# Cross-attention and quantized feed-forward: the score maxima handled once a pair instead of once a batch, scores eight units ahead

### What is the reference?

```python
def reference(x, ctx, ...):
    x = x + xattn(layernorm(x), ctx, Wq, bq, Wk, bk, Wv, bv, Wo, bo)
    x = x + ffn(layernorm(x), w1, w2, w3)
    return x

def xattn(x, c, ...):
    q, k, v = heads(proj(x, Wq, bq)), heads(proj(c, Wk, bk)), heads(proj(c, Wv, bv))
    q, k = rotary(q), rotary(k)
    p = softmax(einsum('bhtc,bhsc->bhts', q, k) / sqrt(8))
    return proj(merge(einsum('bhts,bhsc->bhtc', p, v)), Wo, bo)

def bitlinear(x, w):     # ffn: bitlinear(silu(bitlinear(x, w1)) * bitlinear(x, w3), w2)
    return einsum('bsd,hd->bsh', act_quant(x), weight_quant(w))
```

### What does the change do?

`AHEAD` is 8 instead of 4, so the first scores of pair i+2 begin at unit 8 of step i. The maxima of both batches of a pair are split together (units 8, 9, 10), turned together (unit 11), copied together (unit 12), and stored in one transfer; two loads bring them into `qx`, and the second scores wait for both at unit 0. All of it stands once in SyncE's order, ahead of the stores of the reciprocals and of the parts; before, the second batch's stood behind these. The values are projected at unit 14 instead of 10 and copied at 15. `mx` gets one slot for each of three pairs.

```diff
--- before.py
+++ after.py
@@ -25,7 +25,7 @@
 ROWS = 2 * HC * TERMS
 MROWS = 4
 SLOTS = 3
-AHEAD = 4
+AHEAD = 8
 QC = 32
 HROWS = QC // 2
 DEN = 2 * HEADS * T // P
@@ -42,20 +42,20 @@
 
 
 AT_QK = 0
-AT_MAX_TURNED = (8, 15)
-AT_V, AT_WO = 10, 13
+AT_MAX_TURNED = 11
+AT_V, AT_WO = 14, 13
 AT_PV = (8, 11, 13, 15)
 AT_PV_LATE = (2, 3, 5, 6)
 AT_BIAS = 2
 AT_XN, AT_XN2 = 11, 6
 AT_O_COPY = (0, 6)
-AT_MAX_ROWS = (8, 15)
-AT_V_COPY = 10
+AT_MAX_ROWS = 12
+AT_V_COPY = 15
 AT_STATS, AT_STATS2 = (0, 1), (1, 1)
 AT_ABSMAX2 = (8, 9, 11)
 AT_QUANT = 15
 AT_SWAP = 3
-AT_MAX_SPLIT = ((4, 5, 6), (12, 13, 14))
+AT_MAX_SPLIT = (8, 9, 10)
 AT_RDEN, AT_X1 = 11, 14
 
 FIRST_STEP, LOOP_FROM, LOOPS, LAST_STEP = -4, 3, 3, PAIRS + 2
@@ -165,7 +165,7 @@
         qx = sb("qx", [P, SLOTS, 2, HP, T], BF16)
         kx = sb("kx", [P, SLOTS, 2, HP, 2, T], BF16)
         vx = sb("vx", [P, SLOTS, ST, 2, HP, 2, QC])
-        mx = sb("mx", [P, 2, 2 * HP, 2])
+        mx = sb("mx", [P, SLOTS, 2, 2 * HP, 2])
         m_rest = sb("m_rest", [P, 2, 2 * HP, 2])
         m_parts = sb("m_parts", [P, 2, 2 * HP, 2, 2], BF16)
         m_rows = sb("m_rows", [HP * MROWS, 2, T], BF16)
@@ -178,7 +178,7 @@
 
         q_scr = nc.dram_tensor("q_scr", (SLOTS, 2, HP, 2, HC, TERMS, T), BF16, kind="Internal").ap()
         k_scr = nc.dram_tensor("k_scr", (SLOTS, 2, HP, 2, HC, TERMS, T), BF16, kind="Internal").ap()
-        m_scr = nc.dram_tensor("m_scr", (2, HP, MROWS, T), BF16, kind="Internal").ap()
+        m_scr = nc.dram_tensor("m_scr", (HP, MROWS, 2, T), BF16, kind="Internal").ap()
         r_scr = nc.dram_tensor("r_scr", (HEADS, 2 * T), F32, kind="Internal").ap()
 
         psum = ctx.enter_context(nc.psum_tensor("psum", [P, 8, 512], F32))
@@ -198,7 +198,7 @@
         S = {n: sem(n) for n in names}
         qkx_loaded = [sem(f"qkx_loaded{s}") for s in range(SLOTS)]
         ctx_loaded = [sem(f"ctx_loaded{s}") for s in range(SLOTS)]
-        m_loaded = [sem(f"m_loaded{b}") for b in range(2)]
+        m_loaded = sem("m_loaded")
 
 
         f_bn = sb("f_bn", [P, 6])
@@ -254,14 +254,15 @@
                          ).then_inc(S["ones_loaded"], 16)
 
 
-            def store_maxima(pair, b):
-                sp.wait_ge(S["mt_copied"], 2 * pair + b + 1)
-                sp.dma_start(m_scr[b].rearrange("h r t -> (h r) t"), m_rows[:, b, :]).then_inc(S["m_stored"], 16)
-
-            def load_maxima(pair, slot, b):
-                sp.wait_ge(S["m_stored"], 16 * (2 * pair + b + 1))
-                sp.dma_start(qx[ROWS:ROWS + MROWS, slot, b, :, :],
-                             m_scr[b].rearrange("h r t -> r h t")).then_inc(m_loaded[b], 16)
+            def store_maxima(pair):
+                sp.wait_ge(S["mt_copied"], pair + 1)
+                sp.dma_start(m_scr.rearrange("h r b t -> (h r) b t"), m_rows[:, :, :]).then_inc(S["m_stored"], 16)
+
+            def load_maxima(pair, slot):
+                sp.wait_ge(S["m_stored"], 16 * (pair + 1))
+                for b in range(2):
+                    sp.dma_start(qx[ROWS:ROWS + MROWS, slot, b, :, :],
+                                 m_scr[:, :, b].rearrange("h r t -> r h t")).then_inc(m_loaded, 16)
 
             def step(i, s, q):
                 if live(i + 4) and not at(i, -4, -3):
@@ -296,9 +297,8 @@
                     sp.dma_start(den_cols[:, :], o_raw[HC:P:HROWS, (s - 1) % SLOTS].rearrange("r b t -> r (b t)")
                                  ).then_inc(S["den_gathered"], 16)
                 if live(i + 1):
-                    store_maxima(i + 1, 0)
-                if live(i + 1):
-                    load_maxima(i + 1, (s + 1) % SLOTS, 0)
+                    store_maxima(i + 1)
+                    load_maxima(i + 1, (s + 1) % SLOTS)
                 if live(i - 1):
                     sp.wait_ge(S["rden_done"], i)
                     sp.dma_start(r_scr.rearrange("h (k n) -> (h k) n", n=DEN), rden_cols[:, :]
@@ -314,9 +314,6 @@
                         sp.dma_start(k_rows[:, j:j + n, :],
                                      parts[:, s, part:part + 1, T:2 * T].broadcast_to([P, n, T])
                                      ).then_inc(S["parts_stored"], 16)
-                if live(i + 1):
-                    store_maxima(i + 1, 1)
-                    load_maxima(i + 1, (s + 1) % SLOTS, 1)
 
             def ffn(i, slot):
                 if live(i - 3):
@@ -482,10 +479,10 @@
                         for k, bias in ((0, bq_col), (1, bk_col)):
                             nc.scalar.activation(qk_lin[:, T * k:T * k + T], psum[:, QB, T * k:T * k + T], ACT.Identity,
                                                  bias=bias[:, :]).then_inc(S["qk_biased"], 1)
-                    if u in AT_MAX_ROWS and live(i + 1):
-                        b = AT_MAX_ROWS.index(u)
-                        act.wait_ge(S["mt_ready"], 2 * (i + 1) + b + 1)
-                        nc.scalar.copy(m_rows[:, b, :], misc_bf[0:HP * MROWS, 0:T]).then_inc(S["mt_copied"], 1)
+                    if u == AT_MAX_ROWS and live(i + 1):
+                        act.wait_ge(S["mt_ready"], i + 2)
+                        nc.scalar.copy(m_rows[:].rearrange("r b t -> r (b t)"), misc_bf[0:HP * MROWS, 0:2 * T]
+                                       ).then_inc(S["mt_copied"], 1)
                     if u == AT_V_COPY and live(i + 2):
                         if at(i, -2):
                             act.wait_ge(S["vx_ready"], 1)
@@ -554,12 +551,13 @@
                 if group == 2 * ST - 1:
                     last.then_inc(S["pv_done"], 1)
 
-            def transpose_maxima(pair, b):
-                pe.wait_ge(S["max_split"], 2 * pair + b + 1)
-                for k in range(ST):
-                    last = nc.tensor.transpose(misc_bf[0:HP * MROWS, P * k:P * k + P],
-                                               m_parts[:, b, HP * k:HP * k + HP].rearrange("p h r e -> p (h r e)"),
-                                               ident[:, :])
+            def transpose_maxima(pair):
+                pe.wait_ge(S["max_split"], pair + 1)
+                for b in range(2):
+                    for k in range(ST):
+                        last = nc.tensor.transpose(misc_bf[0:HP * MROWS, T * b + P * k:T * b + P * k + P],
+                                                   m_parts[:, b, HP * k:HP * k + HP].rearrange("p h r e -> p (h r e)"),
+                                                   ident[:, :])
                 last.then_inc(S["mt_ready"], 1)
 
             def step(i, s, q):
@@ -577,8 +575,8 @@
                     if live(i):
 
                         n = UNITS * i + u
-                        if u % 8 == 0:
-                            pe.wait_ge(m_loaded[b], 16 * (i + 1))
+                        if u == 0:
+                            pe.wait_ge(m_loaded, 32 * (i + 1))
                         if positive(n - 1):
                             pe.wait_ge(S["exp_done"], n - 1)
                         for k in range(ST):
@@ -613,23 +611,16 @@
                         mm(psum[:, QB, 0:T], wq_bd[:, :], xn[:, s, :], start=True, stop=True)
                         mm(psum[:, QB, T:2 * T], wk_bd[:, :], ctx_t[:, s, :], start=True, stop=True
                            ).then_inc(S["qk_ready"], 1)
-                    if u == AT_MAX_TURNED[0] and live(i + 1):
-                        if positive(i + 1):
-                            pe.wait_ge(S["mt_copied"], 2 * (i + 1))
+                    if u == AT_MAX_TURNED and live(i + 1):
                         pe.wait_ge(S["v_copied"], 2 * (i + 2))
-                        transpose_maxima(i + 1, 0)
+                        transpose_maxima(i + 1)
                     if u == AT_V and live(i + 2):
                         if live(i + 1):
-                            pe.wait_ge(S["mt_copied"], 2 * (i + 1) + 1)
+                            pe.wait_ge(S["mt_copied"], i + 2)
                         for k in range(ST):
                             last = mm(psum[:, MB, P * k:P * k + P], ctx_t[:, (s + 2) % SLOTS, P * k:P * k + P],
                                       wv_bd[:, :], start=True, stop=True)
                         last.then_inc(S["v_ready"], 1)
-                    if u == AT_MAX_TURNED[1] and live(i + 1):
-                        if live(i + 2):
-                            pe.wait_ge(S["v_copied"], 2 * (i + 3))
-                        pe.wait_ge(S["mt_copied"], 2 * (i + 1) + 1)
-                        transpose_maxima(i + 1, 1)
                     if u == AT_WO and live(i - 2):
                         if live(i + 3):
                             pe.wait_ge(S["qk_biased"], 2 * (i + 4))
@@ -718,7 +709,7 @@
                     if live(i + d):
                         b, hp, k = v // 8, v % HP, (v // HP) % ST
                         dve.wait_ge(S["s1_ready"], UNITS * (i + d) + v + 1)
-                        nc.vector.tensor_reduce(mx[:, b, HP * k + hp, :],
+                        nc.vector.tensor_reduce(mx[:, (s + d) % SLOTS, b, HP * k + hp, :],
```

(22 more changed lines are left out.)

### What did one profiled run look like?

How to read it: one execution, slowest core, us unless ns; L and a number is a source line. 1 busy time by engine, 2 the same in 40 slices (tenths; PEclk the granted TensorE clock), 3 DMA queues, 4 the chain that set the end, 5 groups by cost and what they waited for, 6 DMA issues and landing times. The chain is left out here.

```text
span 384.5 us, 8405 instructions
## 1 busy us (share of the span) xinstructions
PE 305.4 (79%) x2404; PEld 145.1 (38%) x2404; DVE 312.4 (81%) x717; ACT 231.2 (60%) x499; POOL 217.7 (57%) x287
## 2 busy tenths in 40 slices
PE   2046687899989888898888989897979871799984
PEld 1032243354433443343343444343424330465552
DVE  4257979998899999999999999997859226689991
ACT  2110165687677676767767776775847862477761
POOL 6939947556585574858556585854112225255551
PEclk9999589999999999999999999999989997689995
DMA  8982652436356363535646363544611110001111
GB/s 282 270 193 85 138 139 85 100 88 129 102 114 163 92 161 95 126 108 106 161 92 151 102 126 109 106 132 98 137 36 34 34 31 29 2 28 54 41 44 55
DMA packets 68461, 40.13 MB, mean 104 GB/s; under 512 B 8372, under 2 KB 65748, under 8 KB 68436
## 3 DMA queue, kind: packets, MB, share of 16 engines
q1 hardware_dynamic: 66196, 37.21, 39.0%
q10 hardware_dynamic: 2240, 2.62, 2.7%
HBM read 24.35 MB, written 15.20 MB: 103 GB/s over the span
## 5 line engine op out<-in xcount | busy, mean ns | idle before, releaser
L721 DVE TENSOR_REDUCE mx<-psum 128x2 f32<-128x512 f32 x256 | 168.9, 678 | 15.5 <-PE psum L598 14.5
L453 ACT ACTIVATE probs<-psum 128x512 f32<-128x512 f32 x256 | 143.3, 597 | 48.3 <-PE psum L585 47.9
L598 PE MATMUL psum<-kx,qx 96*128 96x512 bf16 x256 | 100.6, 399 | 10.3 <-DMA kx<-k_scr 5.8
L585 PE MATMUL psum<-qx,kx 100*128 100x256 bf16 x512 | 99.1, 277 | 3.0 <-ACT probs L453 1.5
L551 PE MATMUL psum<-probs,vx 128*32 128x256 f32 x1024 | 81.6, 393 | 0.7 <-ACT o_raw L460 0.7
L585 PEld LDWEIGHTS psum<-qx,kx 100*128 100x128 bf16 x512 | 39.0, 98 | 63.6 <-ACT probs L453 27.7
L390 POOL TENSOR_TENSOR o_norm<-o_raw,r_den 128x512 f32<-128x512 f32 x16 | 20.3, 1270 | 33.2 <-DMA r_den<-r_scr 33.1
L551 PEld LDWEIGHTS psum<-probs,vx 128*32 128x32 f32 x1024 | 20.5, 108 | 39.2 <-issue 36.9
L598 PEld LDWEIGHTS psum<-kx,qx 96*128 96x128 bf16 x256 | 25.2, 99 | 23.7 <-DVE mx L721 12.1
L488 ACT COPY m_rows<-psum 16x256 bf16<-16x256 bf16 x32 | 11.6, 361 | 37.2 <-PE psum L560 37.2
L346 POOL TENSOR_SCALAR var_eps<-mean_var 128x1 f32<-128x1 f32 x16 | 3.1, 191 | 54.5 <-DVE mean_var L733 34.0
(11 more groups left out here) (80 smaller groups left out, 459.5 us busy)
## 6 DMA issues: line engine op xcount, KB each, us to landing
qx<-q_scr SPq DMA_DIRECT2D x16, 384.0 KB, 4.4
kx<-k_scr SPq DMA_DIRECT2D x32, 192.0 KB, 5.1
r_den<-r_scr SPq DMA_DIRECT2D x16, 256.0 KB
q_scr<-parts SPq DMA_DIRECT2D x16, 192.0 KB, 2.1
k_scr<-parts SPq DMA_DIRECT2D x16, 192.0 KB, 2.2
ctx_t<-in_ctx SPq DMA_DIRECT2D x16, 128.0 KB, 2.1
q_scr<-parts SPq DMA_DIRECT2D x16, 128.0 KB, 2.1
k_scr<-parts SPq DMA_DIRECT2D x16, 128.0 KB, 2.1
```

The lines of the kernel that those rows point to most:

```text
L453: nc.scalar.activation(probs[:, (2 * s + b) % SLOTS, hp, e].rearrange("p k t -> p (k t)"), psum[:, S2 + u % 2, :], ACT.Exp, scale=float(HC ...
L585: last = mm(psum[:, S2 + u % 2, T * k:T * k + T], kx[0:ROWS + MROWS, s, b, hp, e, P * k:P * k + P], qx[0:ROWS + MROWS, s, b, hp, :], start ...
L598: mm(psum[:, S1 + (s + d + v) % 3, :], qx[0:ROWS, slot, b1, hp1, P * k1:P * k1 + P], kx[0:ROWS, slot, b1, hp1].rearrange("r e t -> r (e t) ...
L721: nc.vector.tensor_reduce(mx[:, b, HP * k + hp, :], psum[:, S1 + (s + d + v) % 3, :].rearrange("p (e t) -> p e t", e=2), axis=AX.X, op=ALU ...
```

### How fast was the old version?

| | before |
|---|---|
| median of 3 runs | 385.05 us (384.97 to 387.04) |
| profiled execution: span | 384.5 us |
| PE busy | 305.4 us (79%) |
| DVE busy | 312.4 us (81%) |
| ACT busy | 231.2 us (60%) |
| POOL busy | 217.7 us (57%) |

### Did it help?

Slower: a run takes 13.8% more time than it did.

The changed kernel takes 440.8 us (median of 4 runs, 434.9 to 441.6), the kernel before 385.0 us. The ratio is 1.138, with a 95% interval from 1.129 to 1.147: slower by 14%.

What follows compares the result with a forecast made beforehand. No engine alone was taken to set the pace: a loop through kx, the maxima and SyncE's stores takes 19.6 us a step against 16.7, over some 11 steps 31 us more, so 416 us, range 395 to 432.

Steps and rivals of the forecast that it cites:

- TensorE's part of the loop: From kx landed to the maxima's copy: unit 8 scores and reduce 1.1 us, three split units 2.4, unit 12 work 2.2.
- What is added is waiting, and VectorE is relieved: Attention loop: one of two split sets leaves VectorE, about 1.5 us a step; the change adds waiting for kx.
- The split instruction of 575 ns: First split instruction on VectorE, taken as 256 numbers; with similar ones behind it, about 1.5 us a step saved.
- kx is three microseconds late at unit 8: First scores at unit 8: TensorE is there at 190.52 us, kx at about 193.8, where unit 12 had just been served.
- A loop of 19.6 us a turn: Kx, unit 8 scores, split, maxima's store and load, parts' stores, next kx: 19.6 us a step against 16.7.
- The terms of transfers: Loop's transfers: maxima's store to load 1.4 us, queue 1.1, six part stores 3.1, landing and loads' issue 2.7, kx 5.6.
- Some 11 of the steps: Attention loop of 16 steps: the longer turn acts in some 11, not the first and last; 31 us more.
- The way out, 363 us if kx lands early enough: If SyncE, freed of its second maxima wait, gets kx loaded early enough, VectorE's 1.5 us over 15 steps give 363 us at best.

### Why was the prediction right in its mechanism and wrong in its size?

The main cause of the 56 us is that the first scores of the next pair now need kx, the loaded keys, at unit 8, while that load hangs, through SyncE's order, on the maxima that are taken at units 8 to 12. With the need of kx at unit 8 taken away, and all else of the change kept, the kernel took 390.0 us against 385 before; with the maxima moved to ScalarE's queue, so that SyncE's stores of the parts (the split queries and keys, from which kx is loaded) no longer wait for them, it took 415.2 us instead of 440.8. The prediction had this loop and fell 24.8 us short, by two steps of its sum: it timed TensorE's part of the loop at a full clock (5.7 us; mostly 7.1 to 7.4 were measured), and it put the loss outside 11 steps at nothing (12 steps wait 2 us or more, and 9.6 us are lost outside them).

- **What is added is waiting, and VectorE is relieved.** Right for VectorE: it is busy 288.4 us instead of 312.4, 1.5 us a step as forecast, and idles 96.5 us before its reduces instead of 15.5. (The split instruction of 575 ns, which the prediction takes for 256 numbers, is by its row 128x16, 2048 numbers.) None of it shows in the time, not even with the need of kx at unit 8 taken away: steps 3 to 11 took 16.88 us there and 16.78 before. For TensorE it is not waits alone: the same 2404 matmuls keep it busy 333.5 us instead of 305.4, at a mean clock of 0.874 instead of 0.949.
- **kx is three microseconds late at unit 8.** Right: the waits are 2.0 to 3.2 us in each of the steps 2 to 11 and 4.1 and 4.7 us in steps 12 and 13. Step 0 waits 0.9 us and step 1 not at all.
- **A loop of 19.6 us a turn.** The loop was right, link by link, and its 11 turns, from the wait for kx in step 2 to that in step 13, take 20.6 us on average. The terms of transfers held, in the turn from 202.10 to 223.05 us: 1.43 us from the maxima's store to their load (1.4), 3.1 us for the six stores (3.1), 8.1 us from there to the kx that is waited for (8.3). This is the failed step: the mis-sized terms are the three that run on TensorE and what follows it, from kx to the maxima's store. They were put at 5.7 us; 7.4 us were measured where the clock fell (202.10 to 209.46), and 5.6 us in the one turn where it stayed (141.48 to 147.04), which took 19.15 us in all. The prediction took TensorE's speed from a kernel that kept it busy. In 10 of the 11 turns the granted clock fell from the level of 2.4 GHz to that of 1.2 GHz at the wait for kx or within the 6 us behind it, and in 7 of them it was low (0.50 to 0.54) over all these 6 us. Filling the wait with matmuls that do nothing brought the clock back to 1.00 (200 to 260 us) and the time from 440.8 to 432.1 us. In the last two turns SyncE also issued the kx loads only 3.2 and 3.8 us behind the stores, against 1.7 to 1.9 before; no run shows why.
- **"Some 11 of the steps", 2.9 us each, and nothing elsewhere.** The other failed step. Of the 54.2 us between the profiled executions, the 12 steps from 2 to 13 lose 44.6 us, 3.7 each (90.96 to 339.00 us against 83.17 to 286.59); 7.8 us are lost ahead of them and 1.8 behind. Of the 24.8 us by which the forecast fell short, some 10 are thus the size of a step, 4 the twelfth step, nearly 10 what is lost outside the 12, and 1.6 the difference between the medians and the profiled executions. Of the 7.8 us ahead of step 2, 4.4 were lost also without the early need of kx, so they belong to the rest of the change; which part of it was not tried.
- **The way out, 363 us if kx lands early enough.** It does not, and it would not have been 363: without the early need of kx the kernel took 390.0 us.

Scores 8 units ahead, on their own in the kernel before, cost 15 to 24 us (407.0 us in the middle), and all of the change but the early need 5 us. The two halves are worse together, 56 us: the earlier need of kx by itself leaves a pair's way from projection to first scores, 26 us, too little room (a step and 7.5 us), and the pair's maxima ahead of the parts in SyncE's order lengthen that way to 30.6 us (192.47 to 223.05). To put the parts' stores first instead was no cure: 463.2 us, because the maxima then wait for parts that come from the projection of the same step.

The Trainium skill (TensorE: Matmul & The Clock Gate, Why this matters for your kernels) warns of gaps between bursts of matmuls, which put the clock back to half rate. The trace agrees in kind, with waits for kx mostly shorter than the gaps that the page names: 2.0 to 3.2 us in steps 2 to 11, and a mean granted clock of 0.83 from 200 to 260 us.

What stays open: how much of the 26 us that ScalarE's queue gave back is cut down by the maxima's slower way there (25.9 us of waits for them instead of 13.3), and what the first steps lose link by link; neither was tried.

### What carries over to other kernels?

In a software pipeline, moving a consumer some units ahead takes the same units from every transfer that feeds it: add up the whole way from producer to first use, with the waits that the issuing queue makes in between for other things, and compare it with the room that is left, for each loop that closes over a step. Count all steps, also those at the ends. And where the new wait falls on TensorE, price the work behind it at the lower clock as well.

### What did the runs show of the hardware?

After an idle gap of 2.17 us the granted clock stood at 0.50 (202.0 to 207.6 us of the changed kernel; 1.00 from 198 to 200), while one of 2.27 us in the same run left it at 1.00 (141.4 to 147.0 us): in this kernel the length of the gap alone does not decide it. TensorE's second scores, 0.39 us for two at the high level, took 0.60 to 0.64 us at the low one. Ten matmuls of 512 columns in the gap, 2.32 us of work thrown away a step, gained 1.6 us a step in the six steps from 153 to 268 us (19.1 instead of 20.7), and 0.5 us a step over the twelve.

A 16 KB store to DRAM landed 1.4 us after its issue on SyncE's queue (changed kernel) and 1.9 us after it on ScalarE's (the run with the maxima there), by the medians of 16.
